# A third dense head (head 5) in the last two chunks, with the dense scores in two PSUM banks by turns

**Trace summary.** How to read it: one execution, slowest core, us unless ns; L and a number is a source line. 1 busy time by engine, 2 the same in 40 slices (tenths; PEclk the granted TensorE clock), 3 DMA queues, 4 the chain that set the end, 5 groups by cost and what they waited for, 6 DMA issues and landing times.

```text
span 5168.0 us, 63280 instructions
## 1 busy us (share of the span) xinstructions
PE 3458.3 (67%) x14840; PEld 2081.0 (40%) x14840; DVE 3716.8 (72%) x12857; ACT 2926.6 (57%) x7662; POOL 3709.9 (72%) x3654
## 2 busy tenths in 40 slices
PE   4234455568768857777778857777778746667767
PEld 2122223344445534444445434445444423334445
DVE  5698769987797698877788598877888867633322
ACT  4367536675574566575575476675585434444443
POOL 0277777777767677777777777777777777777774
PEclk6556565568869868879879968879879757668655
DMA  4255434442333353352343353352342222222221
GB/s 122 66 131 132 101 81 127 112 127 73 97 103 76 85 133 96 89 132 75 86 124 77 96 137 96 89 137 72 90 119 65 68 58 66 64 61 70 58 53 29
DMA packets 219524, 474.43 MB, mean 92 GB/s; under 512 B 76996, under 2 KB 89988, under 8 KB 218116
## 3 DMA queue, kind: packets, MB, share of 16 engines
q0 software_dynamic: 116736, 239.31, 18.1%
q1 hardware_dynamic: 102422, 231.08, 16.5%
HBM read 450.06 MB, written 20.05 MB: 91 GB/s over the span
## 4 chain that ended last, share of the span: by engine, by line
POOL 35%; DVE 20%; issue 18%; PE 16%; ACT 8%; DMA 1%; SPq 0%; DVEq 0%; POOLq 0%; ACTq 0%
POOL rows L707 35%; ACT rows L858 4%; PE small L1671 3%; PE acc L1567 2%; DVE wide L1084 2%; PE wide L1639 2%; PE s_bank L1579 2%; DVE e_ring L1131 1%; PE wide L1517 1%; DVE hot_f L1296 1%; PE wide L1502 1%; DVE wide L1066 1%; PE small L1655 1%; PE wide L1648 1%; DVE arena L1094 1%
## 5 line engine op out<-in xcount | busy, mean ns | idle before, releaser
L707 POOL DMA_INDIRECT rows<-in_tables,row_i x3648 | 3709.4, 1017 | 1396.7 <-issue 1395.2
L858 ACT ACTIVATE rows<-rows,weight 128x128 f32<-128x128 f32 x3648 | 1088.4, 389 | 286.4 <-DMA rows<-in_tables,row_i 286.2
L1579 PE MATMUL s_bank<-turned_parts,select 128*128 128x384 bf16 x1920 | 497.4, 375 | 261.1 <-ACT e_ring L802 260.1
L1567 PE MATMUL acc<-e_ring,t_ring 128*128 128x384 f32 x1280 | 631.3, 579 | 12.4 <-issue 8.5
L1639 PE MATMUL wide<-k_t,q_t 64*128 64x512 f32 (+3 forms) x960 | 495.7, 638 | 80.2 <-issue 61.0
L1671 PE MATMUL small<-rows,ident 128*128 128x128 f32 x2688 | 469.3, 347 | 103.9 <-DVE rows L1390 103.5
L1648 PE MATMUL wide<-ident,prob 128*128 128x128 f32 x1440 | 279.6, 339 | 350.9 <-ACT prob L844 350.4
L1671 PEld LDWEIGHTS small<-rows,ident 128*128 128x128 f32 x2688 | 451.0, 261 | 136.5 <-issue 135.2
L1131 DVE SCALAR_TENSOR_TENSOR e_ring<-m_bank,e_ring 128x384 f32<-128x384 f32 x640 | 353.0, 552 | 209.8 <-ACT e_ring L802 109.8
L1590 PE MATMUL m_bank<-turned_parts,select 128*128 128x384 bf16 x640 | 235.7, 368 | 368.4 <-DVE e_ring L1131 367.5
L1655 PEld LDWEIGHTS small<-k_and_v,prob_t 128*128 128x128 f32 x2880 | 431.5, 228 | 80.5 <-issue 52.9
(11 more groups left out here) (187 smaller groups left out, 5769.8 us busy)
## 6 DMA issues: line engine op xcount, KB each, us to landing
arena<-bc_rows SPq DMA_DIRECT2D x192, 384.0 KB
c_ring<-bc_rows SPq DMA_DIRECT2D x192, 384.0 KB
rows<-in_tables,row_i POOLq DMA_INDIRECT x3648
t_ring<-in_dense_tables SPq DMA_DIRECT2D x160, 256.0 KB
bc_rows<-bc_f SPq DMA_DIRECT2D x48, 384.0 KB
arena<-in_x SPq DMA_DIRECT2D x11, 1024.0 KB, 9.5
arena<-in_x SPq DMA_DIRECT2D x3, 896.0 KB, 12.7
out<-out_s SPq DMA_DIRECT2D x36, 32.0 KB
```

The lines of the kernel that those rows point to most:

```text
L707: nc.gpsimd.indirect_dma_start(rows[:, i % SLOTS, j, :], None, tables, bass.IndirectOffsetOnAxis(ap=row_i[:, g % AHEAD, at:at + 1], axis=0 ...
L858: last = nc.scalar.mul(rows[:, at, j, :], rows[:, at, j, :], weight[:, g % AHEAD, h, j:j + 1])
L1567: nc.tensor.matmul(acc[:, 0:CH], t_ring[:, part % TABLE_SLOTS, done % TABLE_PART, :], e_ring[:, done % E_SLOTS, :], start=(c == 0), stop=( ...
L1579: mm = nc.tensor.matmul(s_bank[:, 0:CH], select[:, c, :], turned_parts[:, n % 2, d, i, :], start=(i == 0), stop=(i == 2))
```

**Old kernel.**

- median of 3 runs: 5163.61 us (5158.28 to 5165.23)
- the profiled execution's own time: 5169.87 us
- its span: 5168.0 us
- busy: TensorE, VectorE, ScalarE, GpSimd: 3458.3, 3716.8, 2926.6, 3709.9 us
- gathers (GpSimd): 3648, the first started at 213.1 and the last at 5106.3 us
- mean granted clock of TensorE: 0.74
- chain that ended last, from 4000 us on: GpSimd's gathers 71.9%, issue 23.0%

**Reference program.**

```python
sim = jnp.einsum('pbnhd,pkhd->pbnhk', q, pk_keys)
scores, idx = jax.lax.top_k(sim, PK_TOPK)                    # 16 of 64, on each of two sides
index = (idx0[..., :, None] + idx1[..., None, :]).reshape(b, n, HEADS, PK_TOPK * PK_TOPK)
score = (scores[0][..., :, None] + scores[1][..., None, :]).reshape(b, n, HEADS, PK_TOPK * PK_TOPK)
final_scores, pk_idx = jax.lax.top_k(score, FINAL_TOPK)      # 16 of the pair sums
final_scores = jax.nn.softmax(final_scores, axis=-1)
...
k = jnp.einsum('bnhk,bnhkd->bnhd', kv_scores, keys_table[ind])
v = jnp.einsum('bnhk,bnhkd->bnhd', kv_scores, values_table[ind])
sim = jnp.einsum('bihd,bjhd->bhij', q, k)                    # causal attention over the batch's tokens
...
return out @ Wo
```

**Modification.** Head 5 becomes dense in chunks 10 and 11, so that three heads of eight are dense there. Its ticks stand between those of heads 3 and 7. From the first tick of chunk 10 on, odd ticks put their scores into the bank `ysum`, in which the scan, over by then, summed its output; a score matmul so waits for the exponential of two ticks before, not of one. In these six tiles the marks and ranks of the dense heads are made ahead of the row numbers of the gathered ones, and only once the scan is over, as they lie in the scan's rings. The plan starts these chunks' dense ticks up to 13 steps ahead in place of 10.

```diff
@@ -54,10 +54,11 @@
 LN_EPS = 1e-5
 DECAY_EPS = 1e-6
 SCAN_EARLY, SCAN_LATE, SCAN_RATE, SCAN_LEAD = 8, 6, 4, 36
-DENSE_LEAD, DENSE_LEAST = 10, 4
+DENSE_LEAD, DENSE_LEAST, THIRD_LEAD = 10, 4, 13
 RANK_EARLY, RANK_LATE, RANK_RATE, RANK_LEAD = 14, 10, 7, 22
 DENSE_FROM = 2
-DENSE_HEADS = (3, 7)
+DENSE_HEADS = (3, 7, 5)
+THIRD_FROM = 10
...
@@ -76,14 +77,24 @@
  MARK, RANKS, SOFTMAX) = range(17)
 
 
+def dense_heads(n):
+
+    return () if n < DENSE_FROM else (3, 7) if n < THIRD_FROM else (3, 5, 7)
+
+
 def dense_tile(g):
 
     return g // 3 >= DENSE_FROM
 
 
+def third_tile(g):
+
+    return g // 3 >= THIRD_FROM
+
+
 def dense_head(g, h):
 
-    return dense_tile(g) and h in DENSE_HEADS
+    return h in dense_heads(g // 3)
...
-    dense = [(COUNTS, 0), (PARTS, 0)] + [(what, d) for d in range(2) for what in (MARK, RANKS)]
+    dense = [(COUNTS, 0), (PARTS, 0)] + [(what, d) for d in range(len(dense_heads(g // 3)))
+                                        for what in (MARK, RANKS)]
+    if third_tile(g):
+        return halves + pairs + dense + rows + [(SOFTMAX, 0)]
     return halves + pairs + rows + (dense if dense_tile(g) else []) + [(SOFTMAX, 0)]
...
-DENSE_UNITS = [(n, d) for n in range(DENSE_FROM, ALL_CHUNKS) for d in range(len(DENSE_HEADS))]
+DENSE_UNITS = [(n, h) for n in range(ALL_CHUNKS) for h in dense_heads(n)]
+UNIT_AT = {key: i for i, key in enumerate(DENSE_UNITS)}
 DENSE_TICKS = len(DENSE_UNITS) * KEY_CHUNKS
+THIRD_TICK = UNIT_AT[THIRD_FROM, 3] * KEY_CHUNKS
...
-            left = units - k % units
+            n = next(n for n in range(DENSE_FROM, ALL_CHUNKS) if k < DENSE_ENDS[n])
+            left = DENSE_ENDS[n] - k
             steps = 12 * n + 3 - step
-            if prepared >= 3 * n + 3 and steps <= DENSE_LEAD:
+            if prepared >= 3 * n + 3 and steps <= (THIRD_LEAD if n >= THIRD_FROM else DENSE_LEAD):
...
-        late = ranks and step > 4 * ranks[0][0] - RANK_LEAD + 4
+        late = ranks and (step > 4 * ranks[0][0] - RANK_LEAD + 4 or not ticks and third_tile(ranks[0][0]))
         while ranks and len(pieces) < (RANK_EARLY if early else RANK_LATE if late else RANK_RATE):
             t, piece = ranks[0]
             if t >= simmed + (not todo or todo[-1][0] != "sim") or t // 3 > outed - 1 or step < 4 * t - RANK_LEAD:
                 break
-            if piece[0] >= COMPARE and step < 4 * (t - AHEAD) + 4:
+            if piece[0] in ((COMPARE, ADD_UP, SOFTMAX) if third_tile(t) else range(COMPARE, SOFTMAX + 1)) and (
+                    step < 4 * (t - AHEAD) + 4):
...
+            if piece[0] == COUNTS and third_tile(t) and (ticks or j < len(SCAN)):
+                break
             pieces.append(ranks.pop(0))
-        unprepared = [t for t, piece in pieces if piece == (RANKS, 1)]
+        unprepared = [t for t, piece in pieces if piece == (RANKS, len(dense_heads(t // 3)) - 1)]
...
+        def turned_of(n, h):
+            return turned_parts[:, n % 2, h // 4, :, :] if h != 5 else third_turned[n % 2]
+
+        def score_bank(k):
+            return ysum if k >= THIRD_TICK and k % 2 else s_bank
+
+        def acc_of(n, h):
+            return acc_t[:, n % 2, h // 4, :] if h != 5 else third_acc[n % 2]
...
-                    nc.scalar.activation(e_ring[:, k % E_SLOTS, :], s_bank[:, 0:CH], ACT.Exp).then_inc(e_ready, 1)
+                    nc.scalar.activation(e_ring[:, k % E_SLOTS, :], score_bank(k)[:, 0:CH], ACT.Exp).then_inc(e_ready, 1)
...
                 lo = g % 3 * P
+                if third_tile(g):
+                    nc.scalar.copy(turned_of(n, 5)[:, :, lo:lo + P], wide[:, 2, :].rearrange("p (a t) -> p a t", t=P))
...
@@ -1570,13 +1635,13 @@
                 k = dense_at(x, 0)
                 if k is not None:
                     unit, c = divmod(k, KEY_CHUNKS)
-                    n, d = DENSE_UNITS[unit]
-                    if c == 0 and d == 0:
+                    n, h = DENSE_UNITS[unit]
+                    if c == 0 and h == 3:
                         pe.wait_ge(wide_use.drained, wide_use.after(("prepare", 3 * n + 2)))
-                    ring_free(pe, e_ready, k)
+                    ring_free(pe, e_ready, k - 1 if k > THIRD_TICK else k)
                     plain(pe)
                     for i in range(3):
-                        mm = nc.tensor.matmul(s_bank[:, 0:CH], select[:, c, :], turned_parts[:, n % 2, d, i, :],
+                        mm = nc.tensor.matmul(score_bank(k)[:, 0:CH], select[:, c, :], turned_of(n, h)[:, i, :],
                                               start=(i == 0), stop=(i == 2))
                     mm.then_inc(s_ready, 1)
...
```

More of the change, by code:

```diff
@@ L101, in row_groups @@
     if dense_tile(g):
-        cuts = (-1, *DENSE_HEADS, HEADS)
+        cuts = (-1, *dense_heads(g // 3), HEADS)
         return [heads for heads in (tuple(range(a + 1, b)) for a, b in zip(cuts, cuts[1:])) if heads]
@@ L123 @@
 GROUP_AT = {key: i for i, key in enumerate((g, h[0]) for g in range(ALL_TILES) for h in row_groups(g))}
-DENSE_UNITS = [(n, d) for n in range(DENSE_FROM, ALL_CHUNKS) for d in range(len(DENSE_HEADS))]
+DENSE_UNITS = [(n, h) for n in range(ALL_CHUNKS) for h in dense_heads(n)]
+UNIT_AT = {key: i for i, key in enumerate(DENSE_UNITS)}
 DENSE_TICKS = len(DENSE_UNITS) * KEY_CHUNKS
+THIRD_TICK = UNIT_AT[THIRD_FROM, 3] * KEY_CHUNKS
 DENSE_LAG = 3
-DENSE = []
-for _k in range(DENSE_TICKS):
-    DENSE += [_k] + [None] * DENSE_LAG * ((_k + 1) % (len(DENSE_HEADS) * KEY_CHUNKS) == 0)
+DENSE, DENSE_ENDS = [], {}
+for _n in range(DENSE_FROM, ALL_CHUNKS):
+    for _h in dense_heads(_n):
+        DENSE += range(UNIT_AT[_n, _h] * KEY_CHUNKS, (UNIT_AT[_n, _h] + 1) * KEY_CHUNKS)
+    DENSE += [None] * DENSE_LAG
+    DENSE_ENDS[_n] = len(DENSE)
 SCAN = []
@@ L192, in make_plan @@
         if k < len(DENSE):
-            units = len(DENSE_HEADS) * KEY_CHUNKS + DENSE_LAG
-            n = DENSE_FROM + k // units
-            left = units - k % units
+            n = next(n for n in range(DENSE_FROM, ALL_CHUNKS) if k < DENSE_ENDS[n])
+            left = DENSE_ENDS[n] - k
             steps = 12 * n + 3 - step
-            if prepared >= 3 * n + 3 and steps <= DENSE_LEAD:
+            if prepared >= 3 * n + 3 and steps <= (THIRD_LEAD if n >= THIRD_FROM else DENSE_LEAD):
                 quota = min(left, max(-(-left // max(1, steps)), DENSE_LEAST))
@@ L461, in program, with marked, sets_of @@
         acc_t = sb("acc_t", [P, 2, 2, CH])
+        apart_3 = sb("apart_3", [P, 1, 2, KEYS])
+        c_flat = c_ring[:].rearrange("p a b c -> p (a b c)")
+        flags_3 = c_flat[:, 0:CANDS].rearrange("p (d c) -> p d c", d=1)
+        taken_3 = c_flat[:, 64:64 + TOP].rearrange("p (d j) -> p d j", d=1)
+        depth_3 = c_flat[:, 128:128 + 2 * TOP].bitcast(U16).rearrange("p (d s j e) -> p d s j e", d=1, s=2, e=2)
+        top_of_3 = c_flat[:, 192:192 + 2 * TOP].bitcast(U16).rearrange("p (d s j e) -> p d s j e", d=1, s=2, e=2)
+        natural_3 = c_flat[:, 256:256 + 4 * KEYS].bitcast(BF16).rearrange("p (d a s k) -> p d a s k", d=1, a=4, s=2)
+        third_turned = [arena[:, 2 * i * CH:2 * (i + 1) * CH].bitcast(BF16).rearrange("p (a t) -> p a t", a=4)
+                        for i in range(2)]
+        third_acc = ring(5, 2)
+        def turned_of(n, h):
[4 more added lines that the diff above has]
+            return acc_t[:, n % 2, h // 4, :] if h != 5 else third_acc[n % 2]
+        def marked(d):
+            return (depth[:, d, :, :, :], top_of[:, d, :, :, :], natural[:, d, :, :, :]) if d < 2 else (
+                depth_3[:, 0, :, :, :], top_of_3[:, 0, :, :, :], natural_3[:, 0, :, :, :])
+        dense_sets = ((slice(3, 8, 4), (3, 7), apart, flags, taken, depth, top_of, natural),
+                      (slice(5, 6), (5,), apart_3, flags_3, taken_3, depth_3, top_of_3, natural_3))
+        def sets_of(g):
+            return dense_sets if third_tile(g) else dense_sets[:1]
         rows_flat = rows[:].rearrange("p h j r -> p (h j r)")
@@ L651, in dense_tick @@
                     sync.dma_start(t_ring[:, part % TABLE_SLOTS, :, :],
-                                   dense_tables[DENSE_UNITS[unit][1], :, q * TABLE_PART:(q + 1) * TABLE_PART, :]
+                                   dense_tables[DENSE_HEADS.index(DENSE_UNITS[unit][1]), :, q * TABLE_PART:(q + 1) * TABLE_PART, :]
                                    ).then_inc(table_in[part % TABLE_SLOTS], 16)
@@ L788, in acc_copy @@
                 if k is not None and k % KEY_CHUNKS == KEY_CHUNKS - 1:
-                    n, d = DENSE_UNITS[k // KEY_CHUNKS]
+                    n, h = DENSE_UNITS[k // KEY_CHUNKS]
                     act.wait_ge(summed, k + 1)
[L791 to L794, removed]
+                    if n >= DENSE_FROM + 2 and h != 5:
+                        act.wait_ge(small_use.filled, small_use.after(("kv", 3 * (n - 2) + 2, h)))
+                    nc.scalar.copy(acc_of(n, h), acc[:, 0:CH]).then_inc(acc_copied, 1)
             def dense_tick(x):
@@ L829, in prepare @@
                 if n >= DENSE_FROM + 2:
```

(71 more changed lines are left out.)

**After the run.** Run time went down by 1.5%.

The changed kernel takes 5086.28 us (median of 4 runs, 5070.43 to 5089.62), the kernel before 5164.42 us (4 runs, 5158.28 to 5167.95): a ratio of 0.9845, 95% interval 0.9825 to 0.9864, so 78 us less. The forecast was 5076 us, with a range of 5042 to 5130. The profiled execution took 5087.73 us; its span is 5085.9 us, against 5168.0.

The account below looks back on a forecast made before the run. GpSimd's gathers were taken to bound the kernel in the last six tiles. From 5164 us, 120 us for 96 gathers came off and 32 us of losses went back on: about 5076 us, range 5042 to 5130.

Parts of the forecast that it names:

- at most 120 us: Last six tiles, from 4386 us on: taking out 96 gathers of 1.25 us each saves at most 120 us.
- The chances: For the whole kernel's time: faster 0.87, same 0.05, slower 0.08.
- The 32 us: Loss set against the 120 us: 16 us over 16 dense steps and 16 us over the last 8 steps.
- The low clock at the end: Last 8 steps, clock 0.50: TensorE busy 20.3 us a step, its chain perhaps 27 against 25, so 2 us lost each.
- The credit for the second score bank: Dense ticks: the second bank takes away part of TensorE's wait for the exponential, 0.41 us a tick.
- The other side: Slower case, chance 0.08: TensorE's order sets these steps; 64 ticks with waits, 195 us, stand against 120, giving 5239 us.
- The 2.07 us a tick: TensorE's cost of a dense tick without waits, 3 x 0.375 + 0.579 + 0.368 us; 132 us for 64 ticks.

**Why the prediction was right, and where its sum was not.**

**The direction and the size were right, and so was their cause.** The forecast was that GpSimd's gathers set the pace of the last six tiles and that 96 of them, 1.25 us each, are worth at most 120 us, of which some 32 would be lost: 5076 us in a range of 5042 to 5130. Measured were 5086.28 us, 78 us less than before. The last gather starts 115.4 us earlier in the trace, and GpSimd issues 49 in 60 us before and after. The main cause of the 78 us is that these gathers are gone (read from the two traces, in which GpSimd keeps its pace; no run put them back by themselves); the main causes of the missing 42 are two lags of the other engines behind GpSimd, one from ahead of step 120, one from the last eight steps. The chances did not fit the sum: 5076 us is 1.7% less than 5164, and 1.55% less was measured. Where less than 2% counts as no change, both are the same time as before, to which the forecast gave 0.05.

**The 32 us were put in the wrong steps.** About 1 us was forecast as lost in each of 16 dense steps (steps with dense ticks; four steps make a tile). In truth the dense steps 121 to 135 ran in 23.5 us, faster than the 25 that GpSimd asks for, and won back part of a lag that was already there. (The clock rose there, as the forecast had it: 0.92 in 4680 to 4740 us, 0.78 before.) The lag arose in the steps 103 to 120, ahead of the stretch that the forecast summed: they took 595.4 us, 544.5 before. At step 120 the engines stood 46.3 us later than before; they won back 22.1 us in the 15 dense steps (352.9 for 375) and lost 9.7 in the last eight (209.7 for 200). The 33.9 us left agree with the 29.2 by which the last row scaling on ScalarE fell further behind the last gather (36.2 us for 7.0) and the 4.6 by which that gather itself came late. The forecast passed over a clause of the plan that makes VectorE take ten ranking pieces a step instead of seven as soon as the scan is over. With that clause undone these steps took 553.9 us and the kernel 5067.87 us (ratio 0.9800 against 0.9845). The clause keeps the lag up rather than starting it: the first six of these steps took 214.2 us with it and 211.2 without, 177.9 before, and the other twelve 381.2, 342.7 and 366.6. The amount of the added ranking has little part in it (with head 5's ranking left out, the 18 steps still took 592.6 us), head 5's ticks have some (581.8 us with the ticks narrowed to 32 of 384 columns). What starts the lag stays open.

**The low clock at the end was seen, and sized too high by the step and too low by its reach.** For the last eight steps 27 us a step and 2 us of loss each were forecast; they took 26.2 us. But the low clock also keeps any lag from being won back, and it lengthens the tail behind the last scaling, 58.8 us (54.7 before, at the low clock as well). With ten matmuls without use added on TensorE in each of the last nine steps the granted clock stood at 0.81 and 0.72 instead of 0.50 and 0.56, the eight steps took 21.4 us each, the tail 42.7 us, and the kernel 5039.95 us. The same idle work in the kernel before brought it from 5170.90 to 5158.98 us only, as there the gathers bound it to the last. With the idle work in both kernels the change is worth about 111 us (96 to 125) of its 120.

The Trainium skill (TensorE: Matmul & The Clock Gate, Part 1) says that a clock gate lets half of the pulses through unless TensorE has lately been busy, 1.2 against 2.4 GHz. The traces agree on the two levels, a granted clock of 1.00 in 3900 to 3960 us of the kernel before and of 0.50 in 4860 to 4920 us of the changed one; but in the latter TensorE's matmuls were busy for 47.39 of the 60 us, so busy time in a profile did not mean the full clock here.

**The credit for the second score bank was wrong.** The dense scores go to two PSUM banks by turns, which was to shorten TensorE's wait for the exponential, 0.41 us a tick, and it did: from 4386 us on this wait is 27.8 us with one bank and gone with two. But TensorE then waits for the mask, 76.1 us with two banks and 56.1 with one, and with all scores in one bank the kernel took 5082.25 us, no slower than with two.

**The other side did not come about.** 195 us of ticks against the 120 us were named as the way to a slower kernel. With head 5's ticks narrowed to 32 of 384 columns the kernel took 5073.88 us, 12 us less, so TensorE's order did not set these steps as a whole. That is no price of the ticks, as the granted clock fell with them (0.50 instead of 0.93 in 4620 to 4680 us). The 2.07 us a tick in the sum of 195 was near by luck: it counts one product matmul a tick, where the page has two (1280 for 640 ticks), and lays end to end three score matmuls of 0.375 us, which overlap. By the busy time of the three groups a tick is (497.4 + 631.3 + 235.7) / 640 = 2.13 us.

What stays open: what starts the lag in the steps 103 to 108; 4.6 us by which the last gather came later than the 120 us say, less than the 12 us over which it scatters (4980.3 to 4992.4) in the traces of the changed kernel and its variants; 4.1 us of tail; and whether both remedies (the clause undone, the idle matmuls) add up, since the lag that one takes away is partly the lag that the other wins back.

**What to carry to other kernels.**

When the engine that set the pace gets less to do, its savings reach the end only where the others can follow: read the lag of the last consumer behind the last producer (here 7.0 us before and 36.2 after), step by step, and it shows where they fall behind. Look also ahead of the stretch that is changed, as a plan that crowds work into earlier steps starts the next stretch late. And take the pace of the others at the clock that they will have there: here 23.5 us a step with the dense ticks, at a granted clock of 0.92, and 26.2 without them at 0.50 to 0.56.

**What the runs showed of the hardware.**

Matmuls whose result nobody uses made the kernel 46 us faster (5086.28 to 5039.95 us), put in the places where TensorE waited for ScalarE, because the granted clock stayed up: 0.81 instead of 0.50 in 4860 to 4920 us, with TensorE's matmuls busy for 50.61 us instead of 47.39. Without them the clock stood at 0.50 in that window with TensorE's matmuls busy for 79% of the time (47.39 of 60 us), behind the end of the dense ticks with their matmuls of 384 columns, while the float32 score, transpose and value matmuls of attention went on. It fell among the dense ticks too when those of head 5 were narrowed to 32 columns: 0.50 instead of 0.93 in 4620 to 4680 us, with the matmuls busy for 54.38 us instead of 51.14.
